# Cross-attention and NF4 feed-forward: five opening identity products on TensorE left out

## The diff under test

One constant goes from 5 to 0. It sets how many times `run_up` multiplies the identity by four copies of itself (128 x 512, float32) at the head of TensorE's program. All else stays as it is, the wait for the identity too.

```diff
-RUN_UP = 5
+RUN_UP = 0
```

## What the kernel has to compute

```python
x = x + xattn(layernorm(x), ctx, mask, wq, wk, wv, wo, qn, kn)
#   32 query heads on 8 key/value heads of 128; rmsnorm of q and k; softmax(q k^T / sqrt(128) + mask) v; @ wo.T
x = x + ffn(layernorm(x), dq(w1), dq(w2), dq(w3))
#   silu(x @ w1.T) * (x @ w2.T) @ w3.T, hidden size 1376
# dq: per block of 64 weights, absmax; each weight / absmax goes to the nearest of 16 codes, times absmax
```

## Baseline

| | before |
|---|---|
| median of 2 runs | 209.79 us (208.72 to 210.85) |
| the profiled execution | 210.25 us |
| its span, slowest core (4) | 208.1 us |
| spans of the 8 cores | 198.3 to 208.1 us |
| granted TensorE clock, by core | 0.984 (core 4) to 1.000 |
| busy, core 4: TensorE, VectorE, ScalarE, GpSimd | 94%, 88%, 87%, 15% |
| the chain that ended last | TensorE 87%, issue 5%, VectorE 3%, DMA 2%, GpSimd 1% |

### Profiler output for the unedited kernel

One profiled execution on the slowest core, in us unless ns is written; L12 is line 12 of the kernel. 1 busy time (PEld: TensorE's weight loads), 2 busy tenths in 40 slices (PEclk: granted clock), 3 DMA queues, 4 the chain that ended last, 5 costly groups with the idle time before them and its releaser, 6 DMA issues.

```text
span 208.1 us, 7117 instructions; the slowest of 8 cores (198.3 to 208.1 us)
## 1 busy us (share of the span) xinstructions
PE 195.7 (94%) x2940; PEld 137.9 (66%) x2940; DVE 182.7 (88%) x323; ACT 180.6 (87%) x369; POOL 31.8 (15%) x46
## 2 busy tenths in 40 slices
PE   7799999999959999994899999999999999999994
PEld 3397778655556575662457656566666579999994
DVE  1999999999965999996658999999999899989980
ACT  8599999999938999899259999999988889999741
POOL 1112025004110331041003004130400210000000
PEclk9999999999979999999699999999999999999999
DMA  6999435987993039949159060870140000000001
GB/s 191 184 314 333 143 148 207 318 277 238 283 319 91 0 110 254 322 145 306 44 173 413 18 202 5 304 309 5 38 167 6 0 5 0 3 3 0 3 2 50
DMA packets 7040, 30.86 MB, mean 148 GB/s; under 512 B 992, under 2 KB 1632, under 8 KB 4576
## 3 DMA queue, kind: packets, MB, share of 16 engines
q1 hardware_dynamic: 7008, 30.41, 44.5%
HBM read 30.15 MB, written 0.26 MB: 146 GB/s over the span
## 4 chain that ended last, share of the span: by engine, by line
PE 87%; issue 5%; DVE 3%; DMA 2%; POOL 1%; POOLq 0%
PE code_ps L569 15%; PE proj_ps L631 14%; PE attn_ps L669 13%; PE code_ps L581 10%; PE turn_ps L543 5%; PE s_ps L650 4%; PE attn_ps L730 4%; PE s_ps L662 4%; PE proj_ps L715 3%; PE proj_ps L607 3%; PE s_ps L607 3%; PE turn_ps L715 3%; PE s_ps L715 3%; DMA w_nat<-in_wff 2%; PE wT_ps L701 2%
## 5 line engine op out<-in xcount | busy, mean ns | idle before, releaser
L805 ACT ACTIVATE mask_counts<-w_nat 128x1024 int16<-128x1024 f32 x77 | 78.5, 1065 | 2.6 <-DVE w_nat L996 2.6
L569 PEld LDWEIGHTS code_ps<-ident_s,masks 64*128 64x128 f16 x1920 | 30.7, 96 | 18.2 <-issue 13.2
L816 ACT ACTIVATE chain_counts<-w_nat 128x960 int16<-128x960 f32 (+2 forms) x42 | 39.9, 978 | 0.0
L569 PE MATMUL code_ps<-ident_s,masks 64*128 64x64 f16 (+1 forms) x1920 | 34.0, 192 | 6.1 <-issue 6.1
L1013 DVE TENSOR_SCALAR masks<-mask_counts 128x1024 int16<-128x1024 int16 x77 | 31.3, 423 | 5.6 <-PE code_ps L569 2.8
L631 PE MATMUL proj_ps<-slab,xT 128*128 128x512 f32 x64 | 32.0, 613 | 0.0
L669 PE MATMUL attn_ps<-slab,ctx_sb 128*128 128x512 f32 x64 | 31.9, 617 | 0.0
L1260 POOL TENSOR_TENSOR rq<-ssq,minus_half 128x4 f32<-128x4 f32 x10 | 14.7, 1468 | 70.5 <-DVE ssq L1127 63.7
L581 PEld LDWEIGHTS code_ps<-ident_s,masks 128*128 128x128 f16 x360 | 20.9, 98 | 6.7 <-issue 3.2
L976 DVE TENSOR_REDUCE safe<-w_nat 128x16 f32<-128x1024 f32 (+2 forms) x17 | 19.9, 1172 | 4.6 <-DMA w_nat<-in_wff 4.6
L581 PE MATMUL code_ps<-ident_s,masks 128*128 128x128 f16 x360 | 22.1, 219 | 1.4 <-DVE masks L1006 0.8
(11 more groups left out here) (98 smaller groups left out, 326.9 us busy)
## 6 DMA issues: line engine op xcount, KB each, us to landing
slab<-in_slabs SPq DMA_DIRECT2D x19, 1024.0 KB, 6.3
w_nat<-in_wff SPq DMA_DIRECT2D x13, 512.0 KB, 6.6
w_nat<-in_wff SPq DMA_DIRECT2D x3, 480.0 KB, 6.2
slab<-in_slabs SPq DMA_DIRECT2D x4, 256.0 KB, 13.1
w_nat<-in_wff SPq DMA_DIRECT2D x1, 288.0 KB, 9.5
ctx_sb<-in_ctxT SPq DMA_DIRECT2D x1, 256.0 KB, 10.4
x_sb<-in_x SPq DMA_DIRECT2D x1, 256.0 KB, 12.1
out<-slab SPq DMA_DIRECT2D x1, 256.0 KB, 2.0
```

The lines of the kernel that those rows point to most:

```text
L569: mm = pe.matmul(code_bank(a, h)[:, t * HALF:t * HALF + rows], mask[lo:lo + HALF, at:at + P], ident_s[lo:lo + HALF, s, lo:lo + rows], star ...
L805: act.activation(to, w, ACT.Relu, bias=bias, scale=scale).then_inc(mask_counted, 1)
L816: act.activation(chain_counts[:, n % CHAIN_RING, 0:chunk_cols(c)], chunk_ap(c), ACT.Relu, bias=bias, scale=scale)\
```

## On the chip

The edit cost 1.4% of the run time.

| | before | after |
|---|---|---|
| median | 209.82 us (10 runs, 206.86 to 212.99) | 211.19 us (11 runs, 209.97 to 212.79) |
| mean of these runs | 209.82 us | 211.45 us |
| ratio, 95% interval | | 1.014 (1.0086 to 1.0195) |
| the profiled execution, its span | 210.25, 208.1 us | 210.59, 208.7 us |
| spans of the 8 cores | 198.3 to 208.1 us | 201.0 to 208.7 us |

The kernel became slower: by 1.4 us in the medians, by 1.6 us (0.3 to 2.9) in the means of all runs, by 2.9 us (1.8 to 4.1) by the ratio.

The account below looks back on a forecast made before the run. The prediction took TensorE, busy 94% of the span, to bound the kernel. It summed 209.8 us before, plus 1.2 for the slow first products, minus 0.3 handed back by later waits, to about 210.7 us, between 208.5 and 212.9 us.

Parts of the forecast that it names:

- the five products free nothing when they go: Opening, 1.51 to 7.70 us: the identity products end before the first mask's making starts at 7.73 us, so nothing waits for them.
- half rate would last 3.4 us, worth 1.8 us of work, 0.6 of it hidden in idle time: First code products from 8.48 us: half rate loses 1.8 us, 0.62 us disappears in idle time, the 64 end about 1.2 us later.
- the other way out that the forecast named: Opening: gaps between the first masks keep TensorE at half rate until about 13.7 us, which would give 212 us.
- later waits hand back 0.3 us: After the opening: waits for transfers later on may hand back a few tenths, entered in the sum as minus 0.3 us.
- the granted clock as 9 tenths or more all through: Whole page of the kernel before: the clock reads so throughout, so the slow opening was taken from weight-load spacing alone.
- The rival of the prediction: Later in the kernel: the later start shifts transfers and low-clock stretches on the slowest core; time near 208.5 us, not slower.

## Looking back

### Why the prediction came out as it did

The forecast was 210.7 us, 0.9 us slower, in a range of 208.5 to 212.9; measured were 211.19 us, 1.4 us slower in the medians and 1.6 us (0.3 to 2.9) in the means. Time and direction held. The sum got there with one part whose errors cancelled and one part that had the wrong sign.

**The main cause.** Without the five products TensorE has done nothing when the first mask is ready, and it runs its first real products at half rate. The 64 code products that follow took 3.75 us on every core before and 4.39 to 5.74 us after, and the first product of keys starts 1.2 us later. Three more kernels in which TensorE had no work shortly before the first mask (none, none with five products of one column, and two products that end by 5.3 us) were late there by 1.08 to 1.13 us; with five products, and five tiny ones ahead of them, it was as early as before (-0.03 us). The rest of the cost comes from waits for TensorE's own program, told below.

**That the five products free nothing when they go** held: they end before the first mask, or nearly so (7.7 to 9.1 us by core, where the first code products of before start at 8.3 to 9.5), and the 64 code products start at 10.42 us against 10.44.

**That half rate would last 3.4 us, worth 1.8 us of work, 0.6 of it hidden in idle time** gave the right 1.2 us partly by luck. Half rate lasted 2.9 us (core 0) to 5.7 us (core 1), about 4.4 in the mean. The first eight products, the first turn and the 64 lost 2.0 us of work; 0.6 were hidden ahead of the 64, and 0.2 more came back before the first product of keys. The long stretches were on the cores whose weights came early, the short ones on late cores. That half rate might last until about 13.7 us, the other way out that the forecast named, is what happened: the rate rose between 12.9 and 14.2 us. The 212 us that it put on this didn't come in the median. The Trainium skill, page "TensorE: Matmul & The Clock Gate", section "What's actually happening", says that the engine's clock is at 1.2 GHz by default and at 2.4 GHz once it has been busy, and that the moment of the change depends on where in a free-running cycle the first matmul falls. The trace agrees in kind, but the spread of nearly 3 us between two cores is wider than the half microsecond either way that this section gives.

**That later waits hand back 0.3 us** is the step that failed. I had taken a microsecond at the start for a microsecond at the end, less some slack, and the 200 us behind the opening for a stretch that the change leaves alone. In a repeat of the change the cores' spans grew by 2.1 us (1.2 to 3.0) in the mean with a start 1.13 us late: nothing came back and about 1 us was added. (In the first measurement, 1.6 us, the part beyond 1.2 is within the noise.) Nor is it a fixed exchange: with two more products behind the first eight, at the full rate, the start was 0.97 us late and the spans grew by 0.3 us (-0.2 to 0.7); with ten opening products it was 2.25 us late and they grew by 1.4 us (0.9 to 1.9).

**What takes its place: TensorE waits for its own program.** Near 60 us, near 98 us and at a few more places TensorE stops for 1 to 3.7 us with no releaser in the trace. The forecast overlooked them. It read the granted clock as 9 tenths or more all through, while the page of the kernel before has 7 and 6 tenths in the slices from 57.2 and 98.8 us, at and behind the two stops of that core; the opening, where it took the rate from the spacing of the weight loads, does read 9. In every profile taken the stops come after fixed numbers of matmul records, whole multiples of about 125.7 apart, and end 1.0 to 1.6 us after an instruction packet has ended. The change takes ten records out ahead of all these places, so every stop falls ten products later in the work: after 109 of 192 code products near 60 us in place of 99. The Trainium skill, page "Runtime: NRT & Kernel Launch", section "Instruction fetch mechanics", says that a program is fetched in blocks of 16 KiB through a DMA queue of the engine's own, at a cost that is mostly hidden. The size agrees (0.38 MB in 23 packets, 16.5 KB each, in the profile's instruction queue); the stops of up to 3.7 us aren't hidden. That the packets come late because the weight transfers go first is likely, with a DMA share of 0.9 and more there, but not shown.

How much of the time hangs on it is known only roughly. Two pairs of kernels have the same work in the opening and differ in the number of TensorE instructions alone. With half rate at the start, five products of one column that restore the old length took 1.0 us (0.0 to 1.9) off the mean span of the cores; with the opening of before, the same five on top took off 0.7 us (0.1 to 1.4). Over all six experiments the part of the cost that the late start doesn't explain falls in order, from +1.0 us with ten records fewer to -0.7 and -0.9 with ten more. That would put somewhat over half of the change's cost on the opening and the rest on the moved stops. The slowest core's time alone doesn't resolve this: the ratios of the two kernels without opening work, 1.0002 (0.9941 to 1.0064) with the five and 1.0136 (1.0048 to 1.0223) without, overlap. Why a shorter program should stop longer (3.5 to 3.9 us per core with six or ten records fewer, 3.1 and 3.5 with as many, 1.9 to 2.7 with more, one execution each) stays open.

**The rival of the prediction**, no loss at all because transfers and the stretches of low clock shift, didn't come: 11 runs after were all above 209.9 us. The stretches of low clock did stay the thing that makes one core the slowest. In the runs after, cores with a mean granted clock below 0.995 had spans of 207.6 us in the mean, the others 202.6 us.

### What to carry to other kernels

Matmuls without a purpose at the head of TensorE's program are worth their place if the engine would otherwise be cold when its first data come and is the bound from then on; they must reach to just before that moment (two that ended 3.1 us early brought nothing) and not beyond it. Price them by the delay that they save in the first real work, not by the end alone, and expect a range at the end. When instructions are put in or taken out ahead of a long unrolled program, count the matmuls ahead of each stop that has no releaser, look whether the stops have moved, and keep a variant with the same number of instructions as a control. And where the runs of a kernel scatter by as much as the change is worth, compare the means of all cores and not the slowest core alone.

### What the runs showed of the hardware

- The granted clock of the first stretch reads 1.00 while the products run at half rate (six weight loads in half a microsecond, then eleven). Count products.
- The rate that was earned is lost in a pause. After idling from 5.3 to 8.4 us TensorE began at half rate again. After a stop of 3.6 us at 95 us the granted clock of core 1 before was 0.50 from 100 to 102 us, that is 1.2 GHz; after the change, cores with a mean granted clock below 0.995 end 5 us after the others, the stops included.
- TensorE's stops without a releaser sit at fixed counts of its matmul records, multiples of about 125.7 apart, and each of the 86 longer than 0.9 us ends 1.0 to 1.6 us after an instruction packet has ended. In the work they move one for one with the matmuls put in or taken out ahead.
- Five float32 products of one column by one column are ten matmul records and take 0.39 us; they don't warm the engine.
